# The second token group of the first feed-forward part by seven products

## What was changed

Only group 0 of the first part stays direct (`NC = 1`). Group 1's rows are now made in the summed form by `rows_start`, `rows_sums`, `rows_low` and `rows_high` at the end of group 0, and group 2's rows as well; the path for direct rows (`high_rows`, `low_rows`, `turn`) is gone. `s_sum` is spread over group 0 (11 of 16) and over the wait behind the row sums (5 of 16). `t_sums` is cut to quarters and run between the low parts of group 1. In group 0, Silu waits for up alone, all weight pieces behind the fifth are made with signs of ScalarE, one absolute sum goes to VectorE, and the down projection leaves two pairs, not one, for its second round.

```diff
-                NC = 2 if first else 1
+                NC = 1
...
-                N_TERN, T_EARLY, T_AFTER = len(TERNARY), 9, (1, 1, 1, 1, 1, 2, 1, 2, 1, 2, 1, 2, 1, 1, 1, 0)
-
-                OWN = [n for n, (w, q, e0, e1) in enumerate(TERNARY) if n < 5 or (w == 2 and e0)]
+                N_TERN, T_EARLY, T_AFTER = len(TERNARY), 9, (1, 1, 1, 1, 1, 1, 1, 2, 1, 1, 2, 2, 2, 2, 0, 0)
+
+                OWN = range(5)
...
-                        def t_sums():
+                        def t_sums(a, b):
 
                             B11, B21, B22, T4, T1, T2, T3 = (wd[:, i, :, :] for i in range(7))
-                            pool.wait_ge(tern_done, N_TERN)
-                            for dst, a, b in ((T1, b12, B11), (T3, B22, b12), (T2, B22, T1), (T4, B21, T2)):
-                                if dst is T4 or dst is T2:
-                                    pool.wait_ge(t_done, 3 if dst is T4 else 1)
-                                nc.gpsimd.tensor_tensor(dst, a, b, ALU.subtract, saturate=False).then_inc(t_done, 1)
+                            for n in range(a, b):
+                                dst, x, y = ((T1, b12, B11), (T3, B22, b12), (T2, B22, T1), (T4, B21, T2))[n // 4]
+                                if n in (8, 12):
+                                    pool.wait_ge(t_done, 4 if n == 8 else 12)
+                                if n == 12:
+
+                                    pool.wait_ge(down_done, after(7))
+                                at = slice(n % 4 * 2, n % 4 * 2 + 2)
+                                nc.gpsimd.tensor_tensor(dst[:, at, :], x[:, at, :], y[:, at, :], ALU.subtract, saturate=False)\
+                                  .then_inc(t_done, 1)
...
-                        S_EARLY = 10
 
                         def direct_group():
                             for p in range(HK):
                                 if p == 5:
+                                    inv_std(1)
                                     pool.wait_ge(tern_done, 2 + AT_DOWN[0])
-                                if p == 6:
-                                    inv_std(1)
...
-                            t_sums()
-                            for i in range(S_EARLY):
+                                for i in {1: (0, 1, 2), 2: (3,), 3: (4, 5), 4: (6, 7), 5: (8, 9), 6: (10,)}.get(p, ()):
+                                    s_sum(i)
+                            inv_std(2)
+
+                            pool.wait_ge(rl_done, after(4))
+                            for i in range(11, 16):
                                 s_sum(i)
...
                         if first:
                             inv_std(0)
                             direct_group()
-                        group(NC - 1)
-                        with pool.Fori(NC, NG - 2) as g:
+                            seven(1, 3, ((0, 3), (3, 6), (6, 9), (9, 12), (12, 16)))
+                        else:
+                            group(0)
+                        with pool.Fori(NC + first, NG - 2) as g:
                             seven(g, g + 2)
...
-                            if first and i < 5 and g == 0:
+                            if first:
                                 act.wait_ge(up_done, i + 1)
                                 act.wait_ge(sc_done, SILU_AT)
                                 acc = first_up(i)
...
-                                for n in pieces_after(i):
-                                    if n not in OWN:
-                                        sign(n)
-                                if 1 <= i <= 4:
-                                    abs_sum(2, i - 1)
                                 if i and i % 2 == 0:
                                     hid_high_direct(i // 2 - 1)
+                                for n in pieces_after(i):
+                                    sign(n)
+                                if i in (4, 6, 8):
+                                    abs_sum(2, {4: 0, 6: 2, 8: 3}[i])
+                            rows_high(1, 0)
                             hid_high_direct(HK - 1)
-                            high_rows(1, 0, CH)
+                            rows_high(1, 1)
+                            for c in range(2):
+                                rows_high(2, c)
...
+                                if i == KE - 2:
+                                    rows_start(1, 0)
+                                    rows_sums(1, 0)
+                            rows_low(1, 0)
+                            rows_start(1, 1)
+                            rows_sums(1, 1)
+                            rows_low(1, 1)
+                            for c in range(CH):
+                                stats(2, c)
+                            dve.wait_ge(stat_done, after(3 * CH))
+                            dve.wait_ge(rl_done, after(2))
+                            variance(2)
+                            out_scales()
+                            add_tile(0)
+                            add_tile(1)
+                            rows_start(2, 0)
+                            rows_sums(2, 0)
+                            rows_low(2, 0)
+                            add_tile(2)
+                            rows_start(2, 1)
+                            rows_sums(2, 1)
+                            rows_low(2, 1)
+                            add_tile(3)
...
                             for i in range(5, KE):
-                                up_gate(0, i)
+                                pe.wait_ge(sil_done, after(i - 1))
+                                up_or_gate(i, 0).then_inc(up_done, 1)
+                                pe.wait_ge(hid_done[i % 2], after(i // 2))
+                                up_or_gate(i, 1).then_inc(ug_done, 1)
                                 between(i)
                             for t in range(2):
-                                down_tile_of(t, 0, HK - 1)
+                                down_tile_of(t, 0, HK - 2)
                             for t in range(2):
-                                down_tile_of(t, HK - 1, HK)
+                                down_tile_of(t, HK - 2, HK)
                             for t in range(2, CH):
                                 down_tile_of(t, 0, HK)
```

More of the change, by code:

```diff
@@ L195, in ffn_part @@
                     masks = [flat_hi[:, 49 * HT:49 * HT + 1024], flat_lo[:, 51 * HT:51 * HT + 1024]]
-                    b12 = late[:, 4736:4736 + HK * HE // 4].bitcast(F8).rearrange("p (k d) -> p k d", k=HK)
+                    b12 = wd[:, 3, :, :]
                     raw_g = late[:, :]
-                    own_masks = [spare[:, 512 * i:512 * (i + 1)].bitcast(F16) for i in range(2)]
                     wsum = sb(ctx, "wsum", [P, 3, 6])
@@ L405, in _ @@
                     def _(sp):
[L406 to L416, removed]
                         def turn_sums(g):
-                            sp.wait_ge(rh_done, after(2 * (g - NC) + 2))
+                            sp.wait_ge(rh_done, after(6 * (g - NC) + 6))
                             sp.wait_ge(rl_done, after(2 * (g - NC) + 2))
@@ L511, in s_sum @@
                             A11, A12, A21, A22 = wu[:, 0:2, at], wu[:, 2:4, at], wg[:, 0:2, at], wg[:, 2:4, at]
[L512 to L515, removed]
+                            if i in (0, 4, 8):
+                                pool.wait_ge(tern_done, {0: 12, 4: 17, 8: 20}[i])
+                            if which % 2:
+                                pool.wait_ge(s_done, i - (1 if which == 1 else 3))
+                            dst, a, b, op = ((S1, A21, A22, ALU.add), (S2, S1, A11, ALU.subtract),
+                                             (S3, A11, A21, ALU.subtract), (S4, A12, S2, ALU.subtract))[which]
                             nc.gpsimd.tensor_tensor(dst, a, b, op, saturate=False).then_inc(s_done, 1)
-                        S_EARLY = 10
                         def direct_group():
@@ L542, in group, with seven @@
                                     inv_std(g + 2)
[L543 to L549, removed]
+                        def seven(g, ln, between=()):
                             for p in range(HK):
@@ L554, in seven @@
                                     inv_std(ln)
+                                for i in between[p:p + 1]:
+                                    t_sums(*i)
                         if first:
@@ L601, in copy_transposed @@
                             nc.scalar.activation(xnt[:, k, :], tr_ps[k % 2][:, :], ACT.Copy).then_inc(xlo_done[k % 2], 1)
[L603 to L609, removed]
                         def rows_high(g, c):
@@ L616, in rows_high @@
                             if first and g < NC + 2 and c == 0:
-                                act.wait_ge(t_done, 4)
-                            act.wait_ge(ln_step, after(6 * n + 6))
+                                act.wait_ge(tern_done, N_TERN)
                             to = rows[g % 2][0][:, c, :, :]
-                            nc.scalar.activation(to[:, 0:2, :], two(tr_ps[0][:, :]), ACT.Copy, scale=XS)
```

(74 more changed lines are left out.)

52 lines of the change are left out of this document (21 added, 31 removed).

## The program it belongs to

```python
def _ffn(x, W_up, W_gate, W_down):            # x: (2, 2048, 512), weights 2048 x 512
    wu, wg, wd = ternary(W_up), ternary(W_gate), ternary(W_down)
    return (silu(x @ wu.T) * (x @ wg.T)) @ wd.T
    # ternary(w): s = mean(|w|) + 1e-8; clip(round(w / s), -1, 1) * s

x = L0_attn_u
x = x + 0.5 * _ffn(_layernorm(x), W_up, W_gate, W_down)
x = x + mamba(_layernorm(x), ...)             # convolution, scan over 2048 steps, two projections
x = x + 0.5 * _ffn(_layernorm(x), W_up, W_gate, W_down)
```

## The kernel as it stood

| | |
|---|---|
| time, median of 3 | 1810.42 us (1810.18 to 1811.08) |
| time of the profiled execution | 1809.33 us |
| its span | 1807.0 us |
| TensorE (PE) busy | 1755.3 us, 97% |
| VectorE (DVE) busy | 1329.1 us, 74% |
| ScalarE (ACT) busy | 926.8 us, 51% |
| GpSimd (POOL) busy | 825.6 us, 46% |
| mean granted TensorE clock | 0.998 |

### Its profile

How to read it: one execution, slowest core, us unless ns; L and a number is a source line. 1 busy time by engine, 2 the same in 40 slices (tenths; PEclk the granted TensorE clock), 3 DMA queues, 4 the chain that set the end, 5 groups by cost and what they waited for, 6 DMA issues and landing times. The chain is left out here.

```text
span 1807.0 us, 35150 instructions
## 1 busy us (share of the span) xinstructions
PE 1755.3 (97%) x13070; PEld 1266.9 (70%) x13070; DVE 1329.1 (74%) x2294; ACT 926.8 (51%) x1391; POOL 825.6 (46%) x553
## 2 busy tenths in 40 slices
PE   6999999999999999999999999999999999999998
PEld 3465888888888844444444444555888888888887
DVE  6838887778875857786786786657787778877655
ACT  7614457465473545445445445435447465474553
POOL 0496444363353515555455455536244362452533
PEclk9999999999999999999999999999999999999999
DMA  7032121311114030212212211111121311112100
GB/s 325 1 94 42 47 42 47 87 41 47 47 41 140 0 102 26 63 36 61 61 35 61 61 35 44 54 64 42 47 42 47 87 39 48 41 47 64 41 24 23
DMA packets 132968, 103.82 MB, mean 57 GB/s; under 512 B 100880, under 2 KB 100880, under 8 KB 131088
## 3 DMA queue, kind: packets, MB, share of 16 engines
q1 hardware_dynamic: 132880, 102.81, 18.9%
HBM read 49.59 MB, written 25.17 MB: 41 GB/s over the span
## 5 line engine op out<-in xcount | busy, mean ns | idle before, releaser
L493 POOL TENSOR_TENSOR f_hlo<-f_h,f_hhi 128x768 f16<-128x768 f32 x135 | 201.9, 1496 | 616.5 <-ACT f_hhi L663 588.3
L1146 PE MATMUL f_down_ps<-wd,f_hhi 128*128 128x256 fp8e4 x1440 | 318.5, 273 | 3.1 <-DVE xa L872 3.1
L1146 PE MATMUL f_down_ps<-wd,f_hlo 128*128 128x256 fp8e4 x1440 | 318.5, 273 | 0.0
L1219 PE MATMUL f_gate_ps<-spare 128*128 128x256 f16 x2496 | 306.2, 272 | 0.2 <-issue 0.2
L1219 PEld LDWEIGHTS f_gate_ps<-spare 128*128 128x128 fp8e4 x2496 | 236.2, 97 | 41.5 <-issue 0.4
L1219 PE MATMUL f_up_ps<-spare,wu 128*128 128x256 f16 x1664 | 213.5, 273 | 0.1
L872 DVE SCALAR_TENSOR_TENSOR xa<-f_down_ps,out_scale,xa 128x512 f32<-128x512 f32 x195 | 136.3, 743 | 60.3 <-PE f_down_ps L1146 60.0
L1219 PEld LDWEIGHTS f_up_ps<-spare,wu 128*128 128x128 fp8e4 x1664 | 160.2, 98 | 21.6 <-issue 0.3
L1146 PEld LDWEIGHTS f_down_ps<-wd,f_hhi 128*128 128x128 f16 x1440 | 140.6, 98 | 21.9 <-issue 5.1
L1591 POOL TENSOR_TENSOR s_am<-s_tri,s_al 128x512 f16<-128x512 f16 x128 | 153.1, 1225 | 6.1 <-DVE s_al L1851 6.1
L1146 PEld LDWEIGHTS f_down_ps<-wd,f_hlo 128*128 128x128 f16 x1440 | 140.7, 98 | 16.2
(11 more groups left out here) (241 smaller groups left out, 3302.6 us busy)
## 6 DMA issues: line engine op xcount, KB each, us to landing
res<-xa SPq DMA_DIRECT2D x16, 1024.0 KB, 4.3
xa<-res SPq DMA_DIRECT2D x16, 1024.0 KB, 5.4
xa<-in_u SPq DMA_DIRECT2D x8, 1024.0 KB, 5.6
xa<-res SPq DMA_DIRECT2D x32, 256.0 KB, 2.6
res<-xa SPq DMA_DIRECT2D x32, 256.0 KB, 2.0
spare<-in_w_up SPq DMA_DIRECT2D x4, 1024.0 KB, 10.6
late<-in_w_gate SPq DMA_DIRECT2D x4, 1024.0 KB, 17.9
late<-in_w_in SPq DMA_DIRECT2D x1, 2320.0 KB, 8.7
```

The costliest lines, as they stand in the source:

```text
L493: last = nc.gpsimd.tensor_tensor(hlo[:, p, a:b, :], src, hhi[:, p, a:b, :], ALU.subtract)
L1146: last = nc.tensor.matmul(at, part[:, p, kind, m * P:(m + 1) * P], wd[:, weight, p, :], start=(p == 0 and part is hhi and (m == 0 or name ...
L1219: last = nc.tensor.matmul(acc[:, j * HT:(j + 1) * HT], w[:, k, e * P:(e + 1) * P], xop[part][:, o, k, :, :], start=(fresh and (j, k, part) ...
```

## Forecast, written ahead of the run

The prediction took TensorE to bound the kernel where the change acts. Its terms, 11.3 + 2 - 3 - 2 = 8 us gained, gave 1802.4 us, with a range from 1798.0 to 1807.5 us.

## Timing with the edit

New time over old: 0.9978, so close to no change.

The changed kernel took 1808.01 us (median of 20 executions, 1805.71 to 1808.62) against 1810.57 us for the kernel before (median of 20). The ratio is 0.9978 with a 95% interval of 0.9971 to 0.9985, so it is faster by 3 to 5 us (the medians alone differ by 2.6 us), about half of the 8 us that were forecast. Its executions fall into two clusters, 9 around 1806.1 and 11 around 1808.2 us. The profiled one took 1808.26 us and is of the upper cluster, span 1806.5 us, mean granted clock 0.993; the profiled one before took 1809.33 us, where its 20 begin at 1809.32, span 1807.0 us, clock 0.998. So this pair of traces shows almost no gain in total. What it does show is where the expected gain went.

What follows compares the result with a forecast made beforehand.

Steps and rivals of the forecast that it cites:

- Group 1 gets the form of group 2: Group 1's up, gate and down: taking group 2's form gains 9.1 + 2.2 = 11.3 us at most.
- Fewer waits in group 0: Group 0: TensorE's waits for hidden rows (4.6 us) and low parts ahead of down (2.3 us) shrink, gaining 2 us.
- New waits at the seam: Between groups 0 and 1: two sets of rows beside adding down tiles, and PSUM for the fifth product, lose 2 us.
- The down sums behind group 1's pairs: Between group 1's low parts: 15.3 us of GpSimd sums move in; 3 us lost, counted together with group 0's weight sums.
- a full GpSimd: Group 1: 3 us busy time and 3 us sums just about fill each 6.1 us pair; overruns reach the hidden buffers.
- VectorE's sums in SBUF held up by a busy GpSimd: VectorE's SBUF sums may be delayed by GpSimd's work; no size of its own, within the 3 us loss.
- The strongest way to the other side: Group 0 and seam: VectorE and GpSimd overrun, TensorE waits some 14 us more, ending at 1815 us; slower had chance 0.07.

## Review

### Where the prediction held and where it failed

The prediction was 1802.4 us, a gain of 8 us, with a range from 1798.0 to 1807.5 us. Measured were 1808.01 us and a ratio of 0.9978, which is a gain of 3 to 5 us: the way that was forecast, but outside the range. The main cause is GpSimd's work on the sums of the down weights (the down sums), which the change puts between the low parts of group 1's hidden rows: it cost 16.7 us where 3 us had been counted for it. The forecast had four terms. Measured by the traces they are 11.3 us and 6.6 us gained and 1.3 us and 16.7 us lost, which is nothing in all, and group 2 does start at 197.9 us, where it had started at 198.0. So the gain of 3 to 5 us is not what is left of the forecast one; the one traced execution of either kernel (1809.33 and 1808.26 us) does not show where it arises. That the sign came out right is therefore not explained by these terms.

**Group 1 gets the form of group 2, counted as 11.3 us gained: right.** With the down sums left out of the changed kernel, group 1 takes 74.0 us (85.3 us before), and the kernel 1791.25 us. The form is worth what group 2 had shown.

**Fewer waits in group 0, counted as 2 us gained: right in kind, too small.** TensorE's waits for hidden rows (4.6 us over groups 0 and 1) and for GpSimd's low parts ahead of down (2.3 us) are gone, and the down projection of group 0 began at 78.06 us in place of 84.63 us, 6.6 us earlier. Silu on up alone, other weight pieces and two pairs left for later came together, and no run separates them. The eleven weight sums that moved into group 0 did no harm: GpSimd was busy 31.75 of the 33 us from 45 to 78 us, but TensorE did not wait.

**New waits at the seam, where VectorE makes two sets of rows while the down tiles of group 0 are added, counted as 2 us lost: about right.** From the start of group 0's down to the start of group 1 it took 29.4 us in place of 28.1. TensorE had one wait of 1.3 us there, for VectorE's adding of down tiles; the rows of group 2 were there when the fifth product wanted their PSUM.

**The down sums behind group 1's pairs, counted as 3 us lost: the step that failed.** They cost 16.7 us: group 1 took 90.7 us, and 74.0 us without them. The prediction named both ways in which they could cost, a full GpSimd and VectorE's sums in SBUF held up by a busy GpSimd, but it priced only the first and added the second as a remark. The first is worth 4.6 us (with fills of the same length, which only write, in place of the sums, group 1 took 78.6 us). Here the prediction had read the row for group 2 too low: 23.9 busy us of 49.0 are 3 us in 6.1 only because GpSimd idles through the window's first 11.6 us, and a pair's low parts take 3.8 us. With three pieces of at least 1.1 us that makes 7 us of work in a pair of 6.2 us. The second way is worth the other 12.1 us. In group 2, GpSimd's low parts and VectorE's pair sums just miss each other, pair after pair: GpSimd rests for 2.4 us of every 6.2 us, and VectorE's four sums of 0.42 us, which read both inputs from SBUF, fall into that rest. The change puts three pieces of down sums exactly there. Where they met, each of the four VectorE sums waited for one GpSimd instruction, so that they took 5.6 us and not 1.7; the product sum behind them came 4 us late; TensorE waited so three times, 10.1 us in all; and after each wait it ran for a while at half clock, another 6.1 us from start to start. The trace before held the signs: the lengths of GpSimd's instructions, its rest in each pair, and, at the end of group 1, among sums of 0.42 us, one that began while a low part of 1.42 us was running:

```profile
173.46 1.38 DVE L394 TENSOR_TENSOR late<-late,f_h 128x256 f32<-128x256 f32 x1
```

In "SBUF — State Buffer", Who interferes with whom, the Trainium skill says that a VectorE instruction with two SBUF inputs contends with a GpSimd instruction that reads SBUF, not with one that only writes it, and it calls the pair of ports that the two engines share an exclusive lock. The runs agree: VectorE's sums took 1.31 us beside pieces of sums of 1.19 us, 4.01 us beside a piece of 3.83 us, and 0.42 us beside fills.

**The strongest way to the other side** was a chain of late weights, rows and low parts in group 0 and at the seam, worth 14 us. A loss of that size did come, but at another place, inside group 1, where the prediction had looked for 3 us.

### What to carry to other kernels

Before filling an engine's pauses, ask what the other engine does in just those pauses; here VectorE's short sums lived in the rest that GpSimd took in each pair, and a trace in which both seem half idle can be one in which they take turns. For an operation with both inputs in SBUF beside a GpSimd that reads SBUF, count as the delay up to one GpSimd instruction for each VectorE instruction, as long as GpSimd has instructions to run, and see what slack the chain has: with four sums in a chain and pieces of 1.19 us this was 4 us; with pieces of 3.83 us only two of the four sums were held up, and it was 5 us. The same work, with twelve of its sixteen pieces moved to a stretch where few VectorE operations have both inputs in SBUF, cost about 3 us instead of 16.7 us, and the kernel took 1795.47 us.

### What the runs showed of the hardware that was not expected

- GpSimd and VectorE changed places instruction by instruction: consecutive VectorE sums and consecutive GpSimd pieces went in step, 0.86 us beside pieces of 0.73 us, 1.31 us beside 1.19 us, 4.01 us beside 3.83 us. GpSimd itself lost nearly nothing (1.19 us a piece against 1.10 us alone).
- A fill that only writes SBUF did not disturb VectorE at all (0.42 us a sum with and without fills beside it), though it kept GpSimd as busy.
- With TensorE kept busy in its waits by extra matmuls, its clock stayed up (1.03 us for eight matmuls instead of 1.97), but group 1 became only 2.7 us shorter and the kernel no faster, as the next wait moved to a pair that had been spared by the slow stretch.
